# A four-layer transformer on eight cores: the look-up of quantised weights is spread otherwise over the stages that carry it

## The chip, the cores and the metric

One Trainium2 chip, all eight cores, each with its own two of the sixteen sequences and no traffic between them. The metric is the device time of one execution in microseconds, that of the slowest core. Below, PE is TensorE, DVE VectorE, ACT ScalarE, POOL GpSimd and SP SyncE.

## The reference

The input is 16 sequences of 256 tokens by 256. Four layers follow, each an attention and a feed-forward network, each with a residual and a layer norm behind it:

```
x = L0_attn_x
x = _layernorm(x + _L0_attn_ref(x, ...), axis=-1)   # a0: 16 heads of 128, one k and v
x = _layernorm(x + _L0_ffn_ref(x, ...), axis=-1)    # f0: fwht, silu(gate) * up, fwht, down
x = _layernorm(x + _L1_attn_ref(x, ...), axis=-1)   # a1: causal, 16 heads of 16
x = _layernorm(x + _L1_ffn_ref(x, ...), axis=-1)    # f1: ternary weights
x = _layernorm(x + _L2_attn_ref(x, ...), axis=-1)   # a2: latent attention
x = _layernorm(x + _L2_ffn_ref(x, ...), axis=-1)    # f2: ternary weights
x = _layernorm(x + _L3_attn_ref(x, ...), axis=-1)   # a3: 32 heads of 8, 8 kv heads
x = _layernorm(x + _L3_ffn_ref(x, ...), axis=-1)    # f3: weights looked up
```

In the last network (f3) each weight is an entry of a table of sixteen, `w = lut[idx]`, for three matrices of 688 by 256.

## The kernel before

One program goes through eleven stages: a0, a stage that folds the Walsh-Hadamard transforms into f0's weights, f0, a1, f1, and so on to f3. An order written out by hand (`order`, with `bring` for exceptions) lists the steps of all stages; each engine plays its part of each step in this order, and semaphores hold it where it needs another engine's result. So every engine's instructions are a fixed queue.

**The look-up** (`LookedUpWeights`) turns f3's indices into weights long before f3. It works in 12 chunks of 128 x 384. Per chunk POOL loads the indices (L592) and makes four compares (L584), ACT takes three absolute values between them (L528), ACT writes eight candidate arrays, here called leaves (L541), DVE merges them pairwise by the compares' bits with seven `copy_predicated` (L563), and POOL stores the result (L610). The work is cut into `self.count = 8 * (len(chunks) + 1) + 4` = 108 steps, eight to a chunk, one leaf in each. Merges lag two steps behind (`LAG`). Some waits close loops: a leaf waits until a merge has freed its buffer (`free`), an absolute value waits for the load of its chunk, the load for the compare of the chunk before.

The steps stand in slots beside the other work of four stages. Before, `LUT_DONE` gave the share of the steps done when a stage ends: 0.35, 0.5, 0.85 and 1.0 of 108, so a0 took steps 0 to 37, f0 38 to 53, a1 54 to 91 and f1 92 to 107. Within a stage `LookUpSpan.due` shares them evenly over the first seven eighths of its slots (`early`): 39 of a0's 44, 14 of f0's 16, 16 of a1's 18, 14 of f1's 16. The last of them stood in a0's slot 38.

**a0** (`wide_stage`) runs two bodies of 16 heads, one per sequence; slots 0 to 21 lie in the first body (which also projects the next sequence's q), 22 to 43 in the second. Per head PE makes scores, DVE their maxima (L2509), PE turns four heads' maxima at a time, DVE copies them to a row (L2469), PE makes the transposed scores and adds this row (L2313, L2319), ACT exponentiates, PE multiplies by v (L2335), DVE divides (L2526). The slots 5 to 22 also hold twelve sums of absolute values on DVE (L373).

**The fold** (`fold_stage`) stands within the second body. DVE scales the down matrix (L1060), then POOL makes five pairs, each a sum and a difference of 128 x 1024: down1, down2, down4, act, mul (L1010 and L1011). Each works on the result of the one before, but mul only waits for PE's eighth fold matmul (L1027). PE's folds 0 to 7 use down4, 8 to 11 act, 12 to 15 mul. In the order, down1 stands between slots 25 and 26, down2 between 28 and 29, down4 between 30 and 31, act between 33 and 34, and mul between 37 and 38.

## Time and profile before

| | |
|---|---|
| Median of 3 runs | 592.08 us (591.6 to 592.59) |
| The profiled execution's own time | 594.87 us |
| Span of its slowest core, core 4 | 593.1 us (the eight: 583.5 to 593.1) |
| PE busy | 82% of the span |
| DVE busy | 74% |
| ACT busy | 50% |
| POOL busy | 29% |

The page gives for each engine how long it was busy, and the timeline gives each instruction's start, duration, the idle time of its engine ahead of it and what ended that. Times below are of core 4. On it a0's first body ends and the second begins near 104 us, f0's own slots run from 184 to 214, a1's from 234 to 298, f1's stage from 303 to 345. f2, a feed-forward stage of twelve slots without look-up, runs from 432 to 458, and 490 to 540 is the middle of a3, an attention without look-up.

### The profile page before, as it was taken

Reading aid. Unit: us, or ns where it says so; the run is one execution under the profiler, and the core shown is the slowest. Engines: PE = TensorE matmul, PEld = TensorE weight load, DVE = VectorE, ACT = ScalarE, POOL = GpSimd, SP = SyncE. Lnnn points to the kernel's source line nnn. Section 1 sums busy time; section 2 is a strip of 40 time slices with the busy share of each in tenths; the row PEclk is TensorE's granted clock in tenths of the full one; section 3 lists DMA queues with packets and bytes.
Section 4 is the critical chain, followed back from the end, with each engine's and each line's share of the span. In section 5 each row is a group of like instructions: output and inputs, shape, how many; then the busy total and the mean of one; then the engine's idle time right before and its main releaser. Section 6 shows DMA issues by size and latency. Waiting matters only on the chain.

```text
span 593.1 us, 9242 instructions; the slowest of 8 cores (583.5 to 593.1 us)
## 1 busy us (share of the span) xinstructions
PE 483.9 (82%) x3418; PEld 412.3 (70%) x3418; DVE 436.6 (74%) x783; ACT 295.6 (50%) x535; POOL 174.5 (29%) x167
## 2 busy tenths in 40 slices
PE   2797999989699987687678759798488778998894
PEld 2786999879588986565468647687477645555793
DVE  3685889998656778998937876799857776664543
ACT  2462655546245865599946721000035356676531
POOL 0121203595500373633511159137002310000101
PEclk9998999989799998879888996999699899999998
DMA  8478321000001220112102110010001100200001
GB/s 236 150 190 229 107 77 54 2 14 15 27 1 31 71 86 13 62 63 64 62 14 68 41 67 1 27 55 27 1 4 43 55 8 20 80 1 1 1 2 36
DMA packets 12428, 31.23 MB, mean 53 GB/s; under 512 B 2400, under 2 KB 4832, under 8 KB 12000
## 3 DMA queue, kind: packets, MB, share of 16 engines
q1 hardware_dynamic: 10560, 25.27, 14.6%
q0 software_dynamic: 1536, 4.72, 2.2%
q10 hardware_dynamic: 288, 0.66, 0.4%
q8 instruction: 28, 0.46, 0.3%
q14 instruction: 16, 0.13, 0.1%
HBM read 27.75 MB, written 2.88 MB: 52 GB/s over the span
## 4 chain that ended last, share of the span: by engine, by line
PE 49%; DVE 28%; ACT 9%; issue 8%; DMA 3%; POOL 2%; DVEq 0%; POOLq 0%; SPq 0%; ACTq 0%
PE banks L849 9%; DVE all_lut_buffers L563 5%; PE banks L867 4%; PE banks L2335 4%; PE banks L2366 3%; PE banks L2252 3%; ACT a_probs L1535 3%; PE banks L1450 3%; PE banks L2313 2%; PE banks L1422 2%; PE banks L1833 2%; PE banks L1398 2%; PE banks L1371 2%; DVE a_big L1998 2%; DVE all_shared L1953 2%
## 5 line engine op out<-in xcount | busy, mean ns | idle before, releaser
L584 POOL TENSOR_SCALAR all_lut_bit<-all_lut_buffers 128x384 uint8<-128x384 bf16 (+1 forms) x36 | 43.5, 1208 | 110.3 <-DVE all_lut_buffers L563 75.1
L541 ACT ACTIVATE all_lut_buffers<-all_lut_low_bit,all_lut,all_lut_steps 128x384 f32<-128x384 bf16 x96 | 66.0, 704 | 6.7 <-DVE all_lut_buffers L563 6.7
L563 DVE COPY_PREDICATED all_lut_buffers<-all_lut_bit,all_lut_buffers 128x384 f32<-128x384 uint8 x84 | 66.4, 790 | 2.7 <-ACT all_lut_buffers L541 1.5
L709 POOL TENSOR_TENSOR all_rstd<-all_mean_var,all_eps 128x2 f32<-128x2 f32 x16 | 3.3, 208 | 200.8 <-DVE all_mean_var L699 195.8
L1535 ACT ACTIVATE a_probs<-banks 128x1024 f32<-128x1024 f32 (+1 forms) x48 | 45.8, 956 | 16.0 <-PE banks L1422 12.5
L1618 DVE TENSOR_REDUCE a_q_pad<-banks 128x4 f32<-128x1024 f32 x32 | 38.7, 1222 | 13.8 <-PE banks L1398 13.7
L849 PE MATMUL banks<-all_xT,f_act 128*128 128x256 f32 x280 | 45.6, 295 | 2.5 <-DVE all_xT L759 2.5
L849 PE MATMUL banks<-all_xT,f_mul 128*128 128x256 f32 x280 | 43.6, 287 | 0.0
L849 PEld LDWEIGHTS banks<-all_xT,f_act 128*128 128x128 f32 x280 | 38.6, 196 | 3.8 <-DVE all_xT L759 3.6
L1398 PE MATMUL banks<-a_kT,a_qT 128*128 128x512 f32 x96 | 36.0, 448 | 6.4 <-DVE a_q_pad L1616 5.7
L849 PEld LDWEIGHTS banks<-all_xT,f_mul 128*128 128x128 f32 x280 | 38.6, 195 | 0.0
L867 PE MATMUL banks<-f_down,f_h 128*128 128x256 f32 (+2 forms) x184 | 30.7, 295 | 9.1 <-DVE f_h L921 9.1
L2435 ACT ACTIVATE a_probs<-banks 128x512 f32<-128x512 f32 x32 | 19.1, 596 | 37.6 <-PE banks L2319 37.5
L2335 PE MATMUL banks<-a_v,a_probs 128*128 128x130 f32 x256 | 35.9, 285 | 2.2 <-DVE a_o L2526 2.2
L2335 PEld LDWEIGHTS banks<-a_v,a_probs 128*128 128x128 f32 x256 | 33.9, 201 | 5.1 <-issue 4.4
L2252 PE MATMUL banks<-all_xT,a_q 128*128 128x256 f32 x192 | 33.0, 315 | 3.3 <-DVE a_q L278 3.2
L867 PEld LDWEIGHTS banks<-f_down,f_h 128*128 128x128 f32 (+2 forms) x184 | 24.8, 191 | 12.4 <-DVE f_h L921 11.6
L2252 PEld LDWEIGHTS banks<-all_xT,a_q 128*128 128x128 f32 x192 | 27.8, 211 | 3.9 <-DVE a_q L278 3.5
L2426 ACT ACTIVATE a_qT<-banks,a_biases 128x256 fp32r<-128x256 f32 x32 | 15.2, 474 | 28.5 <-PE banks L2252 28.5
L1859 PE MATMUL banks<-all_ident,a_big 128*128 128x128 f32 x128 | 19.2, 323 | 12.4 <-DVE a_big L1998 12.4
L2366 PE MATMUL banks<-a_out,a_oT 128*128 128x256 f32 x192 | 27.3, 292 | 2.0 <-DVE a_oT L2459 2.0
L2313 PE MATMUL banks<-a_qT,a_kT 128*128 128x256 f32 x192 | 28.7, 286 | 0.0
(230 smaller groups left out, 1236.9 us busy)
## 6 DMA issues: line engine op xcount, KB each, us to landing
all_shared<-in_a_q SPq DMA_DIRECT2D x4, 512.0 KB, 10.6
a__26112_54<-in_a_out SPq DMA_DIRECT2D x3, 512.0 KB, 12.0
...
a__26112_54<-in_f_act SPq DMA_DIRECT2D x2, 512.0 KB, 9.4
a__26112_54<-in_f_mul SPq DMA_DIRECT2D x2, 512.0 KB, 7.7
a__26112_54<-in_f_down SPq DMA_DIRECT2D x2, 512.0 KB, 4.1
```

The costliest lines, as they stand in the source:

```text
L541: self.nc.scalar.activation(self.leaf(c, v), self.low_bit[:, c % 2], ACT.Identity, scale=self.steps[:, v:v + 1], bias=self.lut[:, 2 * v:2 ...
L563: dve.copy_predicated(to, self.bit[:, c % 2, 3 - bit], of).then_inc(self.merged, 1)
L584: pool.tensor_scalar(to, of, self.THRESHOLDS[k], None, ALU.is_ge).then_inc(self.compared, 1)
L849: last = pe.matmul(pH(n)[:, side], weights[:, wp, c, m * P:(m + 1) * P], turned.xT[:, b, xp, c], start=side == 0 and c == 0 and (wp, xp) = ...
L867: last = pe.matmul(pD(b)[:, t], h[rows, hp, n % H_RING, t * P:(t + 1) * P], w["down"][rows, wp, m], start=m == 0 and t == 0 and (wp, hp) = ...
L1398: last = pe.matmul(of_tile(p, t), qT[:, s, b, t * P:(t + 1) * P], two_alone(s, kb, first)[:, :, start:end], start=True, stop=not causal, s ...
L1535: nc.scalar.activation(probs[:, p % PROB_PAIRS], home_T(p)[:, :, 0:WIDTH], ACT.Exp, scale=scale).then_inc(probs_ready, 1)
L1618: dve.tensor_reduce(to, pS[p % 2][:].rearrange("p t (j q) -> p t j q", j=2), AX.X, ALU.max, negate=True).then_inc(max_ready, 1)
L2252: last = pe.matmul(out, weights[:, wp, c], xT[:, par, xp, c], start=c == 0 and wp == xp == HI, stop=c == DC - 1 and wp == LO)
L2313: pe.matmul(pST[h % 2][:, t], kT[:, par, kp, t * P:(t + 1) * P], qT[:, qp, h], start=t == 0 and kp == qp == HI, stop=False, skip_group_che ...
L2335: last = pe.matmul(pV[:, t, 0:V_COLS], probs[:, h % WIDE_PROBS, kt, t * P:(t + 1) * P], v[:, par, kt], start=t == 0 and kt == 0, stop=kt = ...
L2366: last = pe.matmul(pOut[:, t], oT[:, op, h // 2 % 2, n, t * P:(t + 1) * P], w["out"][:, wp, head], start=head == 0 and t == 0 and op == wp ...
```

## The change

`LUT_DONE` becomes numbers of steps, and a0 gets a list of the slots that may hold look-up steps:

```diff
-    def begin(self, fraction):
-
-        at, self.until = self.until, round(fraction * self.count)
-        return LookUpSpan(self, at, self.until)
+    def begin(self, until, open_slots=None):
+
+        at, self.until = self.until, until
+        return LookUpSpan(self, at, self.until, open_slots)
...
-        return [divmod(self.at + n, 8) for n in share(slot, early(slots), self.until - self.at)] if slot < early(slots) else []
+        chosen = list(self.open_slots or range(early(slots)))
+        if slot not in chosen:
+            return []
+        return [divmod(self.at + n, 8) for n in share(chosen.index(slot), len(chosen), self.until - self.at)]
...
-LUT_DONE = {"a0": 0.35, "f0": 0.5, "a1": 0.85, "f1": 1.0}
+LUT_DONE = {"a0": 58, "f0": 86, "a1": 136, "f1": 188}
+A0_LUT_SLOTS = (*range(25), *range(31, 34), *range(38, 44))
...
-                                   beside=Beside(lut.begin(LUT_DONE["a0"]), sums), load_ahead=(load_out, load_fold, sums.load))
+                                   beside=Beside(lut.begin(LUT_DONE["a0"], A0_LUT_SLOTS), sums), load_ahead=(load_out, load_fold, sums.load))
```

There are still 108 steps that do anything; a step from 108 on falls behind the last chunk and issues nothing. So the real shares are: a0 58 steps (38 before), f0 28 (16), a1 22 (38), f1 none (16). a1's 50 numbers are spread over 16 slots, and its 22 real ones stand in the first eight. No instruction is added or taken away; counted from the order:

| stretch | leaves, before to after | absolute values | merges | compares |
|---|---|---|---|---|
| a0 slots 0 to 9 | 1 to 9 | 4 to 7 | 0 to 4 | 5 to 9 |
| a0 slots 10 to 24 | 15 to 25 | 5 to 9 | 11 to 24 | 7 to 13 |
| a0 slots 25 to 30 | 6 to 0 | 3 to 0 | 6 to 0 | 4 to 0 |
| a0 slots 31 to 37 | 7 to 5 | 3 to 2 | 5 to 3 | 3 to 2 |
| a0 slots 38 to 43 | 1 to 11 | 0 to 4 | 2 to 11 | 1 to 6 |
| f0 | 16 to 28 | 6 to 11 | 14 to 24 | 8 to 14 |
| a1 slots 0 to 6 | 16 to 18 | 6 to 3 | 14 to 18 | 8 to 4 |
| a1 slots 7 to 17 | 22 to 0 | 8 to 0 | 19 to 0 | 11 to 0 |
| f1 | 12 to 0 | 1 to 0 | 13 to 0 | 1 to 0 |

POOL's queue around the fold's last three pairs (`fold_two` and `fold_one` are the fold's buffers, `all_shared` holds the raw act and mul matrices), before:

```order
L1010 TENSOR_TENSOR fold_two_68<-fold_one_67 128x1024
L1011 TENSOR_TENSOR fold_two_68<-fold_one_67 128x1024
L592 DMA all_lut_buffers<-in_f_mul 128x384
L584 TENSOR_SCALAR all_lut_bit<-all_lut_buffers 128x384
L1010 TENSOR_TENSOR fold_one_67<-all_shared 128x1024
L1011 TENSOR_TENSOR fold_one_67<-all_shared 128x1024
L584 TENSOR_SCALAR all_lut_bit<-all_lut_buffers 128x384 x2
L610 DMA looked_up_act<-all_lut_buffers 128x384
L1010 TENSOR_TENSOR fold_two_68<-all_shared 128x1024
L1011 TENSOR_TENSOR fold_two_68<-all_shared 128x1024
L584 TENSOR_SCALAR all_lut_low_bit<-all_lut_folded 128x384
```

The same place now (code lines are three later):

```order
L1013 TENSOR_TENSOR fold_two_68<-fold_one_67 128x1024
L1014 TENSOR_TENSOR fold_two_68<-fold_one_67 128x1024
L584 TENSOR_SCALAR all_lut_bit<-all_lut_buffers 128x384
L610 DMA looked_up_act<-all_lut_buffers 128x384
L584 TENSOR_SCALAR all_lut_low_bit<-all_lut_folded 128x384
L592 DMA all_lut_buffers<-in_f_mul 128x384
L1013 TENSOR_TENSOR fold_one_67<-all_shared 128x1024
L1014 TENSOR_TENSOR fold_one_67<-all_shared 128x1024
L1013 TENSOR_TENSOR fold_two_68<-all_shared 128x1024
L1014 TENSOR_TENSOR fold_two_68<-all_shared 128x1024
L584 TENSOR_SCALAR all_lut_bit<-all_lut_buffers 128x384 x3
```

The compares and the store between act and mul are gone, and mul now stands straight behind act.

DVE's queue around slot 38, between the last fold on down (`a_qT` with the fold's factors) and the first on act, before:

```order
L2526 TENSOR_TENSOR a_o_64<-banks,a_inv_sum_63 128x256
L1067 SCALAR_TENSOR_TENSOR a_qT_55<-banks,all_f_factors,a_qT_55 128x256
L563 COPY_PREDICATED all_lut_buffers<-all_lut_bit,all_lut_buffers 128x384 x2
L2469 CAST a_max_row_62<-banks 128x256
L1067 SCALAR_TENSOR_TENSOR f_act_65<-banks,all_f_factors,f_act_65 128x512
```

And now:

```order
L2529 TENSOR_TENSOR a_o_64<-banks,a_inv_sum_63 128x256
L1070 SCALAR_TENSOR_TENSOR a_qT_55<-banks,all_f_factors,a_qT_55 128x256
L563 COPY_PREDICATED all_lut_buffers<-all_lut_bit,all_lut_buffers 128x384
L2472 CAST a_max_row_62<-banks 128x256
L563 COPY_PREDICATED all_lut_buffers<-all_lut_bit,all_lut_buffers 128x384 x3
L1070 SCALAR_TENSOR_TENSOR f_act_65<-banks,all_f_factors,f_act_65 128x512
```

One merge instead of two stands ahead of the copy of the maxima's row, and three more stand behind it.

ACT's queue in the middle of f0 (L886 is the activation, L894 the rounded half of h), before:

```order
L886 ACTIVATE f_acted_76<-banks,all_f_factors 128x256
L894 CAST f_h_78<-f_h_24896_77 128x256
L541 ACTIVATE all_lut_buffers<-all_lut_low_bit,all_lut,all_lut_steps 128x384
L528 ACTIVATE all_lut_folded<-all_lut_buffers,all_lut_fold_bias 128x384
L541 ACTIVATE all_lut_buffers<-all_lut_low_bit,all_lut,all_lut_steps 128x384
L886 ACTIVATE f_acted_76<-banks,all_f_factors 128x256
L894 CAST f_h_78<-f_h_24896_77 128x256
L541 ACTIVATE all_lut_buffers<-all_lut_low_bit,all_lut,all_lut_steps 128x384
```

And now:

```order
L889 ACTIVATE f_acted_76<-banks,all_f_factors 128x256
L897 CAST f_h_78<-f_h_24896_77 128x256
L541 ACTIVATE all_lut_buffers<-all_lut_low_bit,all_lut,all_lut_steps 128x384 x2
L889 ACTIVATE f_acted_76<-banks,all_f_factors 128x256
L897 CAST f_h_78<-f_h_24896_77 128x256
L541 ACTIVATE all_lut_buffers<-all_lut_low_bit,all_lut,all_lut_steps 128x384
L528 ACTIVATE all_lut_buffers<-all_lut_buffers,all_lut_fold_bias 128x384
L541 ACTIVATE all_lut_buffers<-all_lut_low_bit,all_lut,all_lut_steps 128x384
```

Every slot now carries two leaves, where nearly every one carried one.

## Rows read from the trace of the kernel before

**Rows 1.** The page's first part: busy microseconds, share of the span, instructions

```profile
PE 483.9 (82%) x3418; PEld 412.3 (70%) x3418; DVE 436.6 (74%) x783; ACT 295.6 (50%) x535; POOL 174.5 (29%) x167
```

**Rows 2.** Busy by stretch: length, PE, PEld, DVE, ACT, POOL, clock, DMA, GB/s

```profile
55.00:104.00 49.00, 48.51 (x410) 48.18 (x410) 40.83 (x87) 28.87 (x54) 9.79 (x10) 0.98 0.28 84
104.00:156.30 52.30, 42.78 (x334) 41.08 (x332) 47.37 (x74) 25.81 (x50) 38.00 (x26) 0.96 0.04 13
156.30:181.00 24.70, 23.30 (x131) 17.97 (x132) 11.18 (x22) 9.93 (x16) 0.40 (x1) 0.88 0.03 9
183.90:213.90 30.00, 28.66 (x240) 28.36 (x240) 25.01 (x65) 22.55 (x48) 11.39 (x13) 1.00 0.17 51
234.40:262.60 28.20, 21.13 (x120) 16.38 (x120) 27.17 (x43) 21.57 (x38) 13.35 (x12) 0.82 0.16 52
262.00:298.00 36.00, 27.53 (x242) 19.94 (x241) 31.75 (x55) 34.35 (x60) 18.19 (x20) 0.95 0.19 63
303.00:345.00 42.00, 33.36 (x232) 30.68 (x232) 30.99 (x75) 26.27 (x56) 7.74 (x12) 0.88 0.16 49
432.40:458.40 26.00, 22.51 (x178) 21.00 (x177) 16.05 (x42) 9.70 (x28) 3.79 (x7) 1.00 0.10 26
490.00:540.00 50.00, 45.12 (x337) 26.09 (x335) 33.70 (x43) 35.00 (x45) 0.00 (x0) 1.00 0.08 25
```

**Rows 3.** Look-up instructions: count, shortest/median/longest ns, first and last start

```profile
L541 ACT ACTIVATE all_lut_buffers<-all_lut_low_bit,all_lut,all_lut_steps x96: 691/705/727, 59.0 to 334.1; 128x384 f32<-128x384 bf16 x96
L563 DVE COPY_PREDICATED all_lut_buffers<-all_lut_bit,all_lut_buffers x84: 574/595/5146, 67.6 to 340.0; 128x384 f32<-128x384 uint8 x84
L528 ACT ACTIVATE all_lut_buffers<-all_lut_buffers,all_lut_fold_bias x24: 598/604/633, 32.2 to 294.2; 128x384 bf16<-128x384 int32 x12, 128x384 bf16<-128x384 bf16 x12
```

**Rows 4.** VectorE in order of time: start, us, line, idle before

```profile
50.59 1.22 DVE L373 TENSOR_REDUCE all_absolute_sums<-a__26112_54 128x1 f32<-128x1024 f32 x1 [3.52 <-DMA a__26112_54<-in_f_act]
...
103.99 2.29 DVE L1060 TENSOR_TENSOR fold_one<-all_shared,all_f_factors 128x2048 f32<-128x2048 f32 x1
108.72 1.85 DVE L563 COPY_PREDICATED all_lut_buffers<-all_lut_bit,all_lut_buffers 128x384 f32<-128x384 uint8 x3
...
115.56 1.58 DVE L563 COPY_PREDICATED all_lut_buffers<-all_lut_bit,all_lut_buffers 128x384 f32<-128x384 uint8 x1
...
121.39 5.96 DVE L563 COPY_PREDICATED all_lut_buffers<-all_lut_bit,all_lut_buffers 128x384 f32<-128x384 uint8 x2
...
130.16 3.37 DVE L563 COPY_PREDICATED all_lut_buffers<-all_lut_bit,all_lut_buffers 128x384 f32<-128x384 uint8 x1
...
143.56 1.13 DVE L563 COPY_PREDICATED all_lut_buffers<-all_lut_bit,all_lut_buffers 128x384 f32<-128x384 uint8 x1
...
150.00 5.92 DVE L563 COPY_PREDICATED all_lut_buffers<-all_lut_bit,all_lut_buffers 128x384 f32<-128x384 uint8 x2
```

**Rows 5.** GpSimd in order of time, two pairs of the fold's sums

```profile
120.98 2.40 POOL L1010 TENSOR_TENSOR fold_one<-fold_two 128x1024 f32<-128x1024 f32 x1
123.33 2.38 POOL L1011 TENSOR_TENSOR fold_one<-fold_two 128x1024 f32<-128x1024 f32 x1
...
150.03 2.37 POOL L1010 TENSOR_TENSOR fold_two<-all_shared 128x1024 f32<-128x1024 f32 x1
152.35 2.34 POOL L1011 TENSOR_TENSOR fold_two<-all_shared 128x1024 f32<-128x1024 f32 x1
```

**Rows 6.** TensorE in order of time, its two long waits on VectorE

```profile
128.06 0.67 PE L2299 MATMUL banks<-a_kT,a_qT 128*128 128x256 f32 x2 [2.96 <-DVE a_neg_max L2509]
...
156.28 0.80 PE L2319 MATMUL banks<-a_max_row,all_pick_row 128*128 128x256 f32 x2 [4.94 <-DVE a_max_row L2469]
```

**Rows 7.** ScalarE in order of time, causal attention

```profile
233.95 1.91 ACT L541 ACTIVATE all_lut_buffers<-all_lut_low_bit,all_lut,all_lut_steps 128x384 f32<-128x384 bf16 x3
...
266.89 0.62 ACT L528 ACTIVATE all_lut_buffers<-all_lut_buffers,all_lut_fold_bias 128x384 bf16<-128x384 int32 x1 [0.27 <-DMA all_lut_buffers<-in_f_down]
```

**Rows 8.** GpSimd in order of time, the same chunk of the look-up

```profile
258.40 3.65 POOL L584 TENSOR_SCALAR all_lut_bit<-all_lut_buffers 128x384 uint8<-128x384 int32 x3 [9.02 <-DVE all_lut_buffers L563]
```

More of the change, by code:

```diff
@@ L618, with __init__ @@
 class LookUpSpan(Preparation):
-    def __init__(self, look_up, at, until):
-        self.look_up, self.at, self.until = look_up, at, until
+    def __init__(self, look_up, at, until, open_slots):
+        self.look_up, self.at, self.until, self.open_slots = look_up, at, until, open_slots
     def due(self, slot, slots):
-        return [divmod(self.at + n, 8) for n in share(slot, early(slots), self.until - self.at)] if slot < early(slots) else []
+        chosen = list(self.open_slots or range(early(slots)))
+        if slot not in chosen:
+            return []
+        return [divmod(self.at + n, 8) for n in share(chosen.index(slot), len(chosen), self.until - self.at)]
     def scalar(self, act, slot, slots):
```

## The prediction

> **What bounds the kernel now.** I read the page's first part, then the busy time by stretch, then the timelines where a stretch has idle time. PE has the most work, 483.9 us of 593.1 [rows 1], but the stages differ [rows 2]. In a0's first body (55 to 104) PE is busy 48.51 us of 49: it sets the pace, with DVE at 40.83. In the second body up to 156.3 PE is busy 42.78 of 52.3 and DVE 47.37. In f0 (183.9 to 213.9) PE sets the pace again, 28.66 of 30, DVE 25.01, ACT 22.55. In a1 PE waits: DVE is busy 27.17 of 28.2 in its first seven slots, ACT 34.35 of 36 in the rest. In f1 (303 to 345) no engine is full: PE 33.36 of 42.
>
> DVE's fullness in the second body isn't all work. A merge takes 595 ns in the median but up to 5146 [rows 3], and three in a row take 1.85 us [rows 4]. The two from 121.39 take 5.96, the one at 130.16 takes 3.37, the two from 150.00 take 5.92. Each lies over a pair of POOL's fold sums: 120.98 to 125.71 and 150.03 to 154.69 [rows 5]; both blocks, of two merges each, end 1.6 and 1.2 us behind the pair, a merge's own time and 0.6 to 1.0 us more. With the smaller ones at 115.56 (1.58) and 143.56 (1.13) the six rows exceed 595 ns a merge by 1.0, 4.8, 2.8, 0.5 and 4.7, in all 13.8 us. PE waits for DVE behind two of them, 2.96 us at 128.06 and 4.94 at 156.28 [rows 6]; behind the 3.37 us block it has no such wait. After each wait the granted clock is lower: a mean of 0.96 over 52.3 us is 2.1 us lost, 0.88 over 24.7 is 3.0 [rows 2].
>
> **The parts and their sum.** No instruction is added; what counts is where each stands. Prices: a merge 0.62 us in a row of three [rows 4], a leaf 0.64 in a row of three (1.91) [rows 7] to 0.70 alone, an absolute value 0.60 [rows 3].
>
> 1. a0, opening. A chunk's load is now issued earlier, into a busy DMA. In this stretch DVE stands 3.52 us waiting for a transfer at 50.59 anyway [rows 4], and what ACT waits for its load ahead of that is hidden up to that size. 0; without this cover up to +3.5.
>
> 2. a0, slots 5 to 24 (54 to 104): 17 more merges (28 for 11) are 17 x 0.62 = 10.5 us on DVE. 40.83 + 10.5 = 51.4 us in a stretch of 49: DVE passes PE as the bound. The fullest DVE row, a1's 27.17 of 28.2, is 96% [rows 2]; 51.4 / 0.96 = 53.5. ACT gets 18 leaves and 7 absolute values, 16 us on 28.87, and stays below. Bounds: 0, if the burst falls in PE's shadow, and +7. I take +4.5.
>
> 3. a0, slots 25 to 37. The six merges of slots 25 to 30 go, and with them the blocks at 115.56 and 121.39. PE's 2.96 us and the 2.1 us of clock behind it go: -5. Slot 31 now has one merge, and down4's pair may stand over it; POOL no longer waits for compares, so down4 runs some microseconds earlier, next to slot 31. A block of the size of 3.37 cost PE nothing. Bounds: -6.5 and -1. I take -5.
>
> 4. a0, slot 38. Here the list doesn't keep away from the sums. mul waits for PE's eighth fold matmul, and slot 38 follows DVE's work on that same fold, so the two stand side by side whatever the pace. Before, slot 38's merges and mul began within 0.03 us. Now POOL has nothing between act and mul, so mul starts up to a microsecond ahead, and one merge stands before the copy of the maxima's row that PE waits for. The pair takes 4.7 us [rows 5], mul's head start of up to a microsecond comes off, and 0.6 is added behind it: about 4.5 us instead of 5.92. PE's 4.94 become 3.5; the low clock behind stays. I take -1.4. Bounds: 0, and -7.9 (4.94 and 3.0) if nothing is left of the block.
>
> 5. a0, slots 38 to 43: 9 more merges (5.6 us), 10 leaves (6.4) and 4 absolute values (2.4) where DVE is busy 11.18 of 24.7 and ACT 9.93 [rows 2]. There is room, but the exponentials and the folds' halves queue behind them and PE is 94% busy. Bounds 0 and +4; I take +1.5.
>
> 6. f0: 12 leaves and 5 absolute values are 7.7 + 3.0 = 10.7 on ACT, 22.55 + 10.7 = 33.3 in a stretch of 30; 10 merges are 6.2 on DVE, 31.2. ACT becomes the bound. Its fullest row is 34.35 of 36, 95%: 33.3 / 0.95 = 35.0, so +5. Bounds: +1.2 (DVE's 31.2 alone) and +10.
>
> 7. a1, slots 0 to 6: 4 more merges, 2.5 us on the DVE that is 96% busy: +2.5. Bounds 0 and +5.
>
> 8. a1, the rest: 19 merges (11.8 us of DVE's 31.75), 22 leaves and 8 absolute values (18.9 us of ACT's 34.35) go. PE is left as the fullest with 27.53 of 36. Scores, maxima, exponentials and values still wait for one another, as they do in a3, which has no look-up and where PE is busy 45.12 of 50 [rows 2], 90%. At 90% the 27.53 take 30.5: -5.5. Bounds 0 and -8, PE nearly full.
>
> 9. f1: 13 merges and 12 leaves go. f2, the same stage without look-up, has PE busy 22.51 of 26, 87% [rows 2]. At 87% f1's 33.36 take 38.3: -3.7. Bounds 0 and -8.
>
> Sum: 4.5 - 5 - 1.4 + 1.5 + 5 + 2.5 - 5.5 - 3.7 = -2.1. The profiled execution took 594.87 us, 1.8 more than its span and 2.8 more than the median of 592.08; none of the difference lies in these terms, so I set the sum against the median: 590.0.
>
> A page bears on terms 3 and 4. Rows 4 and 5 show merges held over a whole pair, sum and difference. The Trainium skill ("SBUF — State Buffer", section "SBUF: two separate sides") says that VectorE instructions with two SBUF inputs and GpSimd instructions that read SBUF take an exclusive lock on a shared port pair for one instruction, the other waiting until it ends. By it a merge would be let in between the sum and the difference, and slot 38's block would be some 2.4 us shorter. The trace shows both: the merge at 143.56 came through in 1.13, the three large blocks didn't.
>
> **The rivals.**
>
> A. The forecast: costs in a0 and f0 and gains in a0, a1 and f1 nearly cancel, with a little left over; 590, own range 585 to 595. Chance 0.38.
>
> B. Slower: f0 is paced by the look-up's own loop. In a1 a chunk's first compare starts at 258.40 [rows 8] and the next chunk's first absolute value at 266.89, held by its load [rows 7]: 8.5 us. f0 has one chunk in four slots, 4 x 30/14 = 8.6 us. As long as a chunk takes under 10 us (four slots of the forecast's 35) term 6 holds; above it every further microsecond costs 3.5. a1 took 28.2 us for 17 steps, 1.66 a step; at that pace f0's 28 steps take 46.5, +16.5 instead of +5: 601.5. Against it: in a1 DVE and ACT were full anyway. Chance 0.22.
>
> C. a1 and f1 were held by the look-up alone: terms 8 and 9 at -8 each, 583.2. For it: ACT at 95% in a1, half of it the look-up's. Against: f1 has no full engine. Chance 0.17.
>
> D. a1 and f1 don't gain, their own chains setting the pace: terms 8 and 9 at 0, 599.2. For it: f1's idle time on every engine. Chance 0.13.
>
> E. The merge of slot 38 gets in between mul's two instructions, or ahead of them: 2.4 us less block and no low clock behind it, 590.0 - 2.4 - 3.0 = 584.6. For it 143.56; against it three blocks that lasted the pair. Chance 0.10.
>
> **The numbers.** 0.2% (1.2 us) is about what a measurement of this kernel can tell from no change. No change reaches from 590.9 to 593.3. Of A's 0.38, 0.20 lie below that, 0.10 in it and 0.08 above. Faster: these 0.20, C and E, 0.47; same: 0.10 and the low ends of B and D, 0.15; slower: the rest, 0.38. Range: from below C's 583 to B's 601.5, which leaves out half of B and the far tails: 580 to 601.
>
> **What would show it.** Term 2: DVE above 93% in the last 45 us of a0's first body, PE below 97%, and the body 3 to 6 us longer. Term 3: no merge over 2 us while down1 and down2 run. Term 4: one merge of 3.5 to 5 us ahead of the cast of the maxima's row, and a wait of PE of some 3.5 us behind it. Term 6: f0's 14 slots in about 35 us with ACT busy over 90%. Term 8: ACT at half its share from slot 7 on, some 31 us for the 36. Term 9: 38 us for the 42. Most likely to be wrong are terms 6, 8 and 9, each with 8 us between its bounds, and with them the sign.

## The result and the profile after

The changed kernel takes 588.13 us (median of 4 runs, 587.83 to 588.68), the kernel before beside it 592.34 (4 runs, 591.6 to 593.49): ratio 0.9928, 95% interval 0.991 to 0.9947. The forecast was 590.0. The profiled execution took 587.96 us. In some executions, whatever the kernel, some of the cores or all of them show a lower granted clock and take longer (613.3 us for the profiled one of the moved normalisation, whose cores had 0.80 to 0.86, and 616.61 for one of two with thin leaves on the changed kernel), and the ratios leave these out. The slowest core of the profiled execution is core 7; the rows below are of core 4, as those of before, where nothing else is said.

The page's first part (core 7), as in [rows 1]:

```profile
span 586.2 us, 9242 instructions; the slowest of 8 cores (580.3 to 586.2 us)
PE 477.1 (81%) x3418; PEld 406.9 (69%) x3418; DVE 432.7 (74%) x783; ACT 295.0 (50%) x535; POOL 176.4 (30%) x167
```

Busy time by stretch, columns as in [rows 2]. The rows are, in turn: the first body's slots 5 to 24; the second body up to slot 39; the rest of a0; f0's slots 0 to 13; a1's pairs 0 to 7; a1 from there to 7 us behind pair 15; and f1.

```profile
54.20:108.60 54.40, 51.34 (x430) 50.16 (x430) 50.70 (x104) 38.21 (x71) 21.48 (x23) 1.00 0.31 91
108.60:158.20 49.60, 43.19 (x329) 40.77 (x328) 38.90 (x66) 21.25 (x40) 33.52 (x20) 0.97 0.03 9
158.20:178.20 20.00, 17.10 (x109) 13.27 (x108) 14.70 (x29) 14.35 (x25) 7.51 (x8) 1.00 0.07 21
184.30:218.30 34.00, 30.37 (x239) 28.54 (x237) 29.62 (x73) 31.46 (x65) 18.98 (x21) 1.00 0.23 68
238.80:269.90 31.10, 21.39 (x130) 16.47 (x130) 28.61 (x48) 23.12 (x39) 8.71 (x8) 0.84 0.13 47
269.90:296.20 26.30, 24.37 (x251) 18.68 (x250) 20.86 (x37) 17.59 (x27) 0.54 (x1) 1.00 0.14 49
299.50:335.60 36.10, 31.65 (x232) 28.98 (x232) 23.35 (x62) 18.33 (x43) 4.67 (x9) 0.91 0.22 62
```

Against [rows 2], a0's first body is 5.4 us longer and f0 4.0, both with more work on DVE and ACT. a1's first part is 2.9 longer, the rest of a1 9.7 shorter (26.3 for 36.0), f1 5.9 shorter (36.1 for 42.0). In the second body DVE's busy time fell from 47.37 to 38.90.

VectorE in order of time, where [rows 4] showed its blocks:

```profile
128.14 2.29 DVE L563 COPY_PREDICATED all_lut_buffers<-all_lut_bit,all_lut_buffers 128x384 f32<-128x384 uint8 x1
...
134.25 0.41 DVE L2472 CAST a_max_row<-banks 128x256 fp32r<-128x256 f32 x1
134.58 4.89 DVE L723 TENSOR_SCALAR all_x_all<-all_z,all_mean_var,all_rstd 128x256 f32<-128x256 f32 x2
139.39 0.68 DVE L2512 TENSOR_REDUCE a_neg_max<-banks 128x2 f32<-128x512 f32 x1
...
153.75 2.09 DVE L563 COPY_PREDICATED all_lut_buffers<-all_lut_bit,all_lut_buffers 128x384 f32<-128x384 uint8 x1
155.73 0.41 DVE L2472 CAST a_max_row<-banks 128x256 fp32r<-128x256 f32 x1
156.06 3.73 DVE L563 COPY_PREDICATED all_lut_buffers<-all_lut_bit,all_lut_buffers 128x384 f32<-128x384 uint8 x3
```

GpSimd in order of time, as in [rows 5]: the pair of act and the pair of mul, each with what stands ahead of it:

```profile
133.60 0.60 POOL L592 DMA_DIRECT2D all_lut_buffers<-in_f_mul  x1
134.23 2.40 POOL L1013 TENSOR_TENSOR fold_one<-all_shared 128x1024 f32<-128x1024 f32 x1
136.60 2.40 POOL L1014 TENSOR_TENSOR fold_one<-all_shared 128x1024 f32<-128x1024 f32 x1
152.94 2.44 POOL L1013 TENSOR_TENSOR fold_two<-all_shared 128x1024 f32<-128x1024 f32 x1 [13.95 <-PE banks L1030]
155.34 2.74 POOL L1014 TENSOR_TENSOR fold_two<-all_shared 128x1024 f32<-128x1024 f32 x1
```

TensorE's waits on VectorE in this stretch, as in [rows 6]:

```profile
140.22 0.47 PE L2302 MATMUL banks<-a_kT,a_qT 128*128 128x256 f32 x2 [2.80 <-DVE a_neg_max L2512]
...
156.19 0.51 PE L2322 MATMUL banks<-a_max_row,all_pick_row 128*128 128x256 f32 x2 [1.05 <-DVE a_max_row L2472]
...
162.30 1.13 PE L1030 MATMUL banks<-fold_one,all_f_H 128*128 128x512 f32 x2 [1.61 <-DVE f_act L1070]
```

ScalarE ahead of the last of these waits, a leaf that needs a merge done before it may write:

```profile
159.19 0.71 ACT L541 ACTIVATE all_lut_buffers<-all_lut_low_bit,all_lut,all_lut_steps 128x384 f32<-128x384 bf16 x1 [2.61 <-DVE all_lut_buffers L563]
```

The blocks at down1 and down2 are gone and down4 holds one merge to 2.29 us. But a new one stands at 134.58. It isn't a merge: act's pair holds the first normalisation of the layer norm (L723, a tensor_scalar from SBUF to SBUF of 0.41 us in the median; the row holds its two instructions) for 4.57 us, and the maximum behind it comes late for PE, by 2.80 us. Before, PE lost 2.96 us at 128.06 [rows 6]. So a loss of the same size came back 12 us later.

On core 7 the same pair catches a merge of slot 32, ahead of the maxima's row. VectorE, then TensorE, of core 7:

```profile
132.39 7.05 DVE L563 COPY_PREDICATED all_lut_buffers<-all_lut_bit,all_lut_buffers 128x384 f32<-128x384 uint8 x2
...
140.26 0.41 DVE L2472 CAST a_max_row<-banks 128x256 fp32r<-128x256 f32 x1
```

```profile
140.73 0.80 PE L2322 MATMUL banks<-a_max_row,all_pick_row 128*128 128x256 f32 x2 [5.96 <-DVE a_max_row L2472]
```

That core is 3.7 us behind the next one and alone sets the kernel's time in this execution. The catch isn't all that parts the cores: up to the sixth head's division the eight cores already lie 2.7 us apart here (56.9 to 59.6) and 5.5 in the kernel before (54.1 to 59.6), whose slowest core, core 4, is the one at 59.6.

For the experiments I read each trace by the same landmarks: the sixth head's division, the scaling of down, folds 7 and 8, a0's last division, f0's slots 0 and 15, a1's pairs 0, 7 and 15, f1's slots 0, 3 and 15. Each number is the median over the eight cores, in us:

```
                     first   scale to  fold   to a0's  f0     a1 pairs  a1 pairs  a1 to  f1
                     body    fold 7    7 to 8 end      0-15   0-7       7-15      f1     3-15
before               44.4    45.6      9.9    18.1     34.7   28.1      28.4      19.6   27.2
changed              49.9    44.6      8.2    16.7     39.0   31.1      19.2      16.8   21.7
shares alone         48.4    57.2      8.8    17.9     38.9   31.1      19.2      17.3   21.7
list alone           45.8    44.6      5.3    17.1     34.7   27.9      28.4      19.8   26.7
only a1/f1 shares    44.4    45.7      9.9    18.1     34.7   34.1      36.9      19.4   21.7
changed, thin merges 44.5    44.2      7.0    15.5     37.3   26.9      20.5      16.4   21.7
changed, thin leaves 49.2    42.9      7.8    16.2     37.0   30.8      18.6      17.2   21.7
before, thin merges  43.4    42.6      8.9    17.6     33.4   25.7      26.4      21.2   22.5
before, thin leaves  44.4    45.6      10.0   18.1     34.7   27.9      28.0      18.0   26.0
before, both thin    43.4    42.6      9.0    17.1     33.4   25.0      23.4      19.6   22.2
12 in a1, 10 in f1   50.7    43.1      8.2    16.7     39.5   21.0      20.2      17.6   23.9
act pair clear       51.7    39.1      9.7    18.3     39.2   31.1      19.2      16.4   21.7
all three edits      49.4    39.1      5.3    15.9     40.0   25.9      20.9      16.4   23.4
```

### The profile page after: what moved, and what is told of

Its sections match the earlier page's. It is cut to its first block, busy times and chain, and to the rows that moved or that the text cites. A ratio compares the mean times of both kernels' runs of the same rounds, so it can differ in the third digit from the quotient of the medians.

```text
span 586.2 us, 9242 instructions; the slowest of 8 cores (580.3 to 586.2 us)
## 1 busy us (share of the span) xinstructions
PE 477.1 (81%) x3418; PEld 406.9 (69%) x3418; DVE 432.7 (74%) x783; ACT 295.0 (50%) x535; POOL 176.4 (30%) x167
## 4 chain that ended last, share of the span: by engine, by line
PE 42%; DVE 26%; ACT 11%; issue 10%; POOL 5%; DMA 4%; SPq 0%; DVEq 0%; POOLq 0%; ACTq 0%
DVE all_lut_buffers L563 5%; PE banks L852 5%; PE banks L2338 3%; PE banks L1453 3%; PE banks L1374 3%; PE banks L1401 3%; ACT a_probs L1538 3%; PE banks L870 2%; PE banks L1425 2%; PE banks L1862 2%; PE banks L2369 2%; PE banks L1836 2%; DVE all_shared L1956 2%; PE banks L2255 2%; DMA all_shared<-in_a_q 2%
## 5 line engine op out<-in xcount | busy, mean ns | idle before, releaser
L584 POOL TENSOR_SCALAR all_lut_bit<-all_lut_buffers 128x384 uint8<-128x384 bf16 (+1 forms) x36 | 45.2, 1255 | 90.8 <-DVE all_lut_buffers L563 62.0
L563 DVE COPY_PREDICATED all_lut_buffers<-all_lut_bit,all_lut_buffers 128x384 f32<-128x384 uint8 x84 | 62.0, 742 | 1.2
L852 PE MATMUL banks<-all_xT,f_act 128*128 128x256 f32 x280 | 44.8, 291 | 2.9 <-DVE all_xT L762 2.9
L1374 PE MATMUL banks<-all_ident,a_q_pad 128*128 128x128 f32 x128 | 22.0, 302 | 10.2 <-ACT a_qT L1522 8.6
```

The lines of the kernel that those rows point to most:

```text
L563: dve.copy_predicated(to, self.bit[:, c % 2, 3 - bit], of).then_inc(self.merged, 1)
L584: pool.tensor_scalar(to, of, self.THRESHOLDS[k], None, ALU.is_ge).then_inc(self.compared, 1)
L852: last = pe.matmul(pH(n)[:, side], weights[:, wp, c, m * P:(m + 1) * P], turned.xT[:, b, xp, c], start=side == 0 and c == 0 and (wp, xp) = ...
L1374: last = pe.transpose(bank[:, 2 * b + t], pad[:, s, t, (2 * i + b) * P:(2 * i + b + 1) * P], consts["ident"])
```

## The experiments

**The new shares without the list.** Which half of the change carries the gain.

```diff
-                                   beside=Beside(lut.begin(LUT_DONE["a0"], A0_LUT_SLOTS), sums), load_ahead=(load_out, load_fold, sums.load))
+                                   beside=Beside(lut.begin(LUT_DONE["a0"]), sums), load_ahead=(load_out, load_fold, sums.load))
```

> The changed kernel with its shares (58, 86, 108 steps done at the end of a0, f0, a1) but without the list of slots: a0's 58 steps stand evenly in its first 39 slots. Theory (the list is worth about what the second body lost to merges held by the fold's sums, less what the denser first body costs): the stretch from DVE's scaling of the down matrix to the last division of a0, 73.6 us before and 69.5 in the changed kernel by the median core, is 74 to 77 us; the first body is 1 to 2 us shorter than in the changed kernel; in all 591 to 594. Rival (the list brings nothing, the shares do it all): 587 to 589, and that stretch at 69 to 71.

Measured: 600.43 us (5 runs, 598.52 to 605.57), ratio 1.0161 [1.0121, 1.0201]. The table shows where: 57.2 us from the scaling to fold 7. Core 4's row of that stretch and PE's longest waits in it and behind it:

```profile
106.80:164.00 57.20, 45.58 (x323) 43.49 (x322) 44.30 (x76) 29.85 (x58) 38.85 (x27) 0.88 0.06 19
```

```profile
121.66 0.80 PE L2322 MATMUL banks<-a_max_row,all_pick_row 128*128 128x256 f32 x2 [4.73 <-DVE a_max_row L2472]
146.27 0.79 PE L2322 MATMUL banks<-a_max_row,all_pick_row 128*128 128x256 f32 x2 [6.00 <-DVE a_max_row L2472]
169.48 0.80 PE L2322 MATMUL banks<-a_max_row,all_pick_row 128*128 128x256 f32 x2 [4.30 <-DVE a_max_row L2472]
```

With 58 steps spread over all slots PE waits three times for the maxima's row, and the granted clock is 0.88. So with these shares the list is worth 12 us (the median core takes 594.2 for 581.8 us in the profiled executions). The rival is refuted; the theory had the sign, but its 74 to 77 us from the scaling to a0's last division came to 83.9, and its 591 to 594 in all to 600.43.

**The list without the new shares.**

```diff
-LUT_DONE = {"a0": 58, "f0": 86, "a1": 136, "f1": 188}
+LUT_DONE = {"a0": 38, "f0": 54, "a1": 92, "f1": 108}
```

> The changed kernel with the list of slots but the old shares (38, 54, 92, 108). Theory: the first body gets 28 steps instead of 22 and grows by 1 to 2 us, not by 7; the second body is at 69 to 71 us; f0, a1 and f1 take as long as before; in all 589 to 591. Rival (the first body's cost comes from the list's clustering, not from the number of steps): first body 5 us longer, in all 594.

Measured: 588.19 us (10 runs, 586.53 to 590.89), ratio 0.9951 [0.993, 0.9972]. That is the changed kernel's time within the intervals, and the first body grew by 1.4 us, as the theory said; the scaling to a0's last division came to 67.0, below its 69 to 71. So the list alone carries the gain. On top of the list the new shares cost 2.4 us in a0's opening, 4.1 in the first body, 2.9 between folds 7 and 8 and 4.3 in f0, 3.2 in a1's first pairs, and save 12.2 in the rest of a1 and 5.0 in f1: they are nearly a draw, 16.9 us against 17.2.

**a1 and f1 with 54 and 0 steps, all else as before.** Here the shares of a0 and f0 and all slots of a0 are those of the kernel before. The edit is against the changed kernel.

```diff
-LUT_DONE = {"a0": 58, "f0": 86, "a1": 136, "f1": 188}
+LUT_DONE = {"a0": 38, "f0": 54, "a1": 108, "f1": 108}
...
-                                   beside=Beside(lut.begin(LUT_DONE["a0"], A0_LUT_SLOTS), sums), load_ahead=(load_out, load_fold, sums.load))
+                                   beside=Beside(lut.begin(LUT_DONE["a0"]), sums), load_ahead=(load_out, load_fold, sums.load))
```

> The kernel before with only the last steps moved: a0 and f0 keep 38 and 16 steps, a1 takes all 54 that are left, f1 none. Theory (a1's length follows from the work that the look-up puts on ACT and DVE there): f1 is 6 us shorter as in the changed kernel, a1 10 to 14 us longer than before; in all 595 to 600. Rival 1 (a1 is paced by the look-up's own loop, 1.66 us a step): a1 26 us longer, in all 610. Rival 2 (a1 has room): a1 3 us longer, in all 589.

Measured: 599.25 us (4 runs, 598.31 to 600.84), ratio 1.0138 [1.0117, 1.0159]. Sixteen more steps cost a1's pairs 0 to 15 6.0 and 8.5 us, 0.9 us a step and a little over the 10 to 14 us expected (rival 1 had 26, rival 2 had 3); taken out of f1 they give 5.5, 0.34 a step. What a step costs hangs on how full its stretch is.

**The normalisation behind act's pair.** The changed kernel with the first sequence's normalisation placed later in the order.

```diff
+        bring(order, a0, [("normalise", (0, 0))], (a0, "scoresT", (1, 12)))
```

> The changed kernel with one step moved: the layer norm's scaling of the first sequence, which stands ahead of the scores of head 12 of the second body and is held 4.2 us by the fold's act pair on seven cores, now stands behind the transposed scores of head 12, where that pair has ended. Theory (this block and the low clock behind it ate the gain of the second body): the second body is 3 to 5 us shorter, in all 583 to 586. Rival (the act pair then holds the next thing, a merge or the mul pair, or PE waits for the act pair itself): 587 to 589.

Measured: 587.78 us (11 runs, 580.58 to 613.3), ratio 0.9909 [0.9875, 0.9943]. The time misses the 583 to 586 expected. Only a stretch at a granted clock of 1.00 is read here: cores 2 and 4, the scaling to fold 7:

```profile
105.70:145.80 40.10, 37.56 (x305) 36.26 (x304) 29.45 (x61) 18.78 (x37) 28.88 (x19) 1.00 0.04 11
```

```profile
107.00:147.00 40.00, 37.50 (x303) 36.17 (x303) 29.42 (x60) 18.74 (x37) 28.83 (x19) 1.00 0.04 11
```

40 us instead of 44.6: that is what the held normalisation and the clock behind it had cost. In the changed kernel cores 0, 3 and 5 kept a clock of 1.00 and took 43.1, four others 44.6 to 44.8 at 0.96; so the wait itself is worth 3.1 us and the clock some 1.6 more. On cores 3 and 5 of this run a merge of slot 32 was caught instead, and the stretch took 47.7 and 47.6. Core 3:

```profile
132.59 6.99 DVE L563 COPY_PREDICATED all_lut_buffers<-all_lut_bit,all_lut_buffers 128x384 f32<-128x384 uint8 x2
```

The time is that of the slowest core, so one caught core of eight is enough to lose much of the edit's gain. Over the seven runs that the ratio counts the median core took 578.7 us and the slowest 585.6 (medians); that a catch is what parts them in each is likely, but only the profiled execution shows it.

**Thin merges and thin leaves, on both kernels.** Each copies or writes 8 columns, with counts and waits unchanged; the four expectations say what each leaves out. One line each:

```diff
-        dve.copy_predicated(to, self.bit[:, c % 2, 3 - bit], of).then_inc(self.merged, 1)
+        dve.copy_predicated(to[:, 0:8], self.bit[:, c % 2, 3 - bit, 0:8], of[:, 0:8]).then_inc(self.merged, 1)
```

```diff
-        self.nc.scalar.activation(self.leaf(c, v), self.low_bit[:, c % 2], ACT.Identity, scale=self.steps[:, v:v + 1],
+        n = self.CHUNK if v == 0 or (c == 0 and v in (1, 2, 3, 4)) else 8
+        self.nc.scalar.activation(self.leaf(c, v)[:, 0:n], self.low_bit[:, c % 2, 0:n], ACT.Identity, scale=self.steps[:, v:v + 1],
```

> The changed kernel, each merge of the look-up copying 8 of its columns (384 or 256) instead of all; 84 merges and every wait stay. It leaves out most of the merged values, so the later weights are not those of the reference. A merge should fall from about 0.6 us to about 0.1. Read by stretch, as medians over the cores. Theory M (VectorE's merges set the pace of a0's first body and of a1's first half): the first body from the fifth head's division to the first column-sum scaling goes from 49.9 us back to 44.4 or less, a1's pairs 0 to 7 from 31.1 to 27 or less, f0's slots 3 to 13 stay within 1 us of 27.2, because ScalarE paces them. Rival L (the look-up's own loop over GpSimd, ScalarE and VectorE paces f0): a chunk's loop gets 7 x 0.5 = 3.5 us shorter, so f0's 27.2 falls by 3 us or more. Rival S (the first body is slowed by ScalarE's leaves or by its loads): the first body stays above 48.

> The changed kernel, each leaf of the look-up on ScalarE written 8 columns wide, but for the first leaf of each chunk and four of the first chunk; the number of leaves and every wait stay. It leaves out most of the leaves' values. A leaf falls from 0.64 to 0.70 us to about 0.2. Theory M: a0's first body stays within 1.5 us of 49.9, f0's slots 3 to 13 go from 27.2 back to 23.5 to 24.5 (ScalarE was their bound), a1's pairs 0 to 7 stay at 30 or more. Rival S: the first body falls below 47. Rival L: f0 falls by 3 us as well, so it is the pair of this run and the thin-merge run that tells: a loop gets shorter in both, ScalarE's bound only in this one.

How much thinner they became, from the look-up's groups (count, shortest/median/longest ns), the merges first, then the leaves:

```profile
L563 DVE COPY_PREDICATED all_lut_buffers<-all_lut_bit,all_lut_buffers x84: 108/169/2119, 51.0 to 254.7; 128x8 f32<-128x8 uint8 x84
```

```profile
L542 ACT ACTIVATE all_lut_buffers<-all_lut_low_bit,all_lut,all_lut_steps x96: 377/386/709, 41.5 to 261.1; 128x8 f32<-128x8 bf16 x80, 128x384 f32<-128x384 bf16 x16
```

A thin merge takes 0.17 us instead of 0.60; a thin leaf still takes 0.39 instead of 0.70 (I had expected 0.2), so the second is the weaker test. On the changed kernel thin merges took the first body from 49.9 to 44.5 and a1's pairs 0 to 7 from 31.1 to 26.9; thin leaves left both (49.2, 30.8). VectorE's merges pace these two, as theory M had it. The core 4 rows of the first body with thin merges, and of f0's slots 3 to 13 with thin leaves:

```profile
56.80:101.40 44.60, 44.03 (x378) 43.83 (x378) 36.56 (x95) 35.31 (x66) 18.15 (x19) 1.00 0.31 93
```

```profile
187.00:212.10 25.10, 23.46 (x184) 22.24 (x184) 23.05 (x57) 20.10 (x52) 14.28 (x16) 1.00 0.29 84
```

In the first PE is full again (44.03 of 44.60). In f0 thin leaves give 2.2 us of slots 3 to 13 (to 25.0, where theory M had 23.5 to 24.5), thin merges 1.0; over slots 0 to 15 it is 2.0 and 1.7. So ScalarE is the first bound in the middle of f0, but not the only one there, and no run shows a loop that paces it (rival L wanted 3 us from either). Times: 570.91 us with thin merges, 581.84 with thin leaves.

> The kernel before, each merge copying 8 columns only. It leaves out most of the merged values. It tells what a1's second half (pairs 7 to 15: 28.4 us before, 19.2 changed) and f1's slots (3 to 15: 27.2 before, 21.7 changed) gained from in the change, which took 19 merges and 22 leaves from the one and 13 and 12 from the other. Theory V (VectorE's merges held them): a1's second half falls to 22 us or less, f1's to 24 or less. Rival A (ScalarE's leaves did): both stay within 2 us of 28.4 and 27.2. The fold's stretch with its blocks falls by less than 2 us of 45.6, since a merge held by GpSimd's sums waits however few columns it copies.

> The kernel before, each leaf 8 columns wide but for the first of a chunk and four of the first chunk. It leaves out most of the leaves' values. Theory V: a1's second half stays within 3 us of 28.4, f1's slots within 2 us of 27.2. Rival A: a1's second half falls to 22 us or less and f1's to 24 or less. If either run gives only part, leaves and merges hold these stretches together, in one chain from compare to leaf to merge.

> The kernel before, with merges and leaves both 8 columns wide (but for the first leaf of a chunk and four of the first chunk); it leaves out most of the merged and the leaves' values. Thin merges alone took 2.0 us off a1's second half (28.4) and thin leaves alone 0.3, where the change took 9.2 off it. Theory T (two engines are nearly full there, VectorE at 25.5 and ScalarE at 27.1 of 28.2 us, and each alone keeps the pace): with both thin the second half falls to 22 us or less, f1's slots 3 to 15 to 22.5. Rival W (the steps cost by their waits, each a chain from compare to leaf to merge in the queues of the attention, however short): it stays at 25 or more.

The core 4 rows of a1's pairs 7 to 15: thin merges, thin leaves, both thin.

```profile
248.70:275.10 26.40, 21.09 (x195) 15.38 (x194) 19.46 (x46) 26.04 (x47) 13.42 (x14) 1.00 0.22 72
```

```profile
257.90:285.30 27.40, 21.55 (x202) 16.10 (x200) 25.98 (x46) 21.81 (x47) 14.34 (x16) 1.00 0.27 82
```

```profile
249.90:273.40 23.50, 20.86 (x200) 15.95 (x198) 19.51 (x47) 21.69 (x46) 13.69 (x14) 1.00 0.25 82
```

With thin merges ACT is full, 26.04 of 26.40. With thin leaves DVE is, 25.98 of 27.40. Neither theory V nor rival A held alone: two engines were nearly full side by side, and thinning one uncovers the other. With both thin the stretch takes 23.4, between theory T's 22 and rival W's 25. The leaves' remaining 0.39 us keep ACT at 21.69 of 23.5, which speaks for T, but the change itself came to 19.2: what the waits between the engines add isn't settled. The stretch of the fold's blocks (scaling to fold 7) fell by 3.0 us with thin merges, not by under 2. In f1 thin merges alone give 4.7 of the change's 5.5 us and thin leaves 1.2: VectorE's merges held f1, though DVE was busy 30.99 of 42 us there [rows 2]. Times, one run each: 579.86 and 591.47 beside 594.27 of before, and 572.14 beside 594.72 of before on another chip.

**Twelve steps in a1 and ten in f1.** In the changed kernel a1 took 22 steps, all in its first eight slots, since its span was laid out for 50 of which only 22 exist; f1 took none.

```diff
-LUT_DONE = {"a0": 58, "f0": 86, "a1": 136, "f1": 188}
+LUT_DONE = {"a0": 58, "f0": 86, "a1": 98, "f1": 108}
```

> The changed kernel with the shares 58, 86, 98, 108: a1 takes 12 steps, over all its early slots, where it took 22 in the first eight, and f1 takes 10 where it had none. Theory P (a step costs by how full its stretch is: in a1's first half VectorE is busy 28.6 of 31.1 us, in f1 no engine is over 94%): a1's pairs 0 to 7 fall from 31.1 to 24 to 27 us, pairs 7 to 15 rise from 19.2 to 21 to 23, f1's slots 3 to 15 rise from 21.7 to 23 to 25; 2 to 4 us faster than the changed kernel, 584 to 586. Rival Q (a step costs the same 0.4 to 0.6 us everywhere): the sum stays within 1 us and the time at 588.

Measured: 583.8 us (4 runs, 582.15 to 586.71) against 594.72 of before on that chip, ratio 0.9815 [0.9781, 0.985]. Core 4, a1's pairs 0 to 7, 7 to 15, f1's slots 3 to 15:

```profile
241.30:262.30 21.00, 16.64 (x120) 12.76 (x120) 20.23 (x33) 13.81 (x24) 4.80 (x5) 1.00 0.20 60
262.30:282.50 20.20, 19.81 (x198) 15.74 (x197) 19.54 (x36) 16.38 (x27) 3.67 (x4) 1.00 0.19 63
...
306.50:330.50 24.00, 20.33 (x154) 18.73 (x155) 19.15 (x46) 14.71 (x35) 3.72 (x7) 1.00 0.29 82
```

The first pairs fell by 10.1 us, more than theory P's 4 to 7; the granted clock there rose from 0.84 to 1.00 as well, which P had left out; the others rose by 1.0 and 2.2. DVE is now busy 96%, 97% and 80% of the three, where it was 92%, 90% and 72%: the room in the second and third is used.

**Act's pair cleared.** The changed kernel with its shares, without slots 31 to 33 in the list, and with the normalisation moved as above.

```diff
-A0_LUT_SLOTS = (*range(25), *range(31, 34), *range(38, 44))
+A0_LUT_SLOTS = (*range(25), *range(38, 44))
...
+        bring(order, a0, [("normalise", (0, 0))], (a0, "scoresT", (1, 12)))
```

> The changed kernel with two of the three edits of the run before alone: no look-up steps in slots 31 to 33, and the first sequence's normalisation behind the act sums. Slot 38 and the shares 58, 86, 136 stay, so 58 steps stand in 31 slots. Theory B (the gain of the second body was given back because the act sums held the normalisation for 4.2 us, or on one core a merge, and down4's difference a merge for 1.8): the stretch from the first column-sum scaling to the eighth fold falls from 44.6 to 39 to 40 us on every core, that behind it stays at 8.2, the spread of the cores falls below 5 us; a0's first body, with five steps more, takes up to 2 us of it back. 583 to 585 where the changed kernel took 588. Rival N (what the shorter stretch showed in the run before came from slot 38 and from the smaller share): the stretch stays above 43 and the time at 587 or more.

Measured: 588.46 us (10 runs, 586.95 to 597.22), ratio 0.9934 [0.99, 0.9968]: no faster than the changed kernel. Core 4, the scaling to fold 7 and fold 7 to 8, then PE's wait behind it:

```profile
112.70:151.90 39.20, 37.49 (x308) 36.57 (x308) 26.37 (x58) 14.99 (x30) 21.44 (x13) 1.00 0.01 1
151.90:161.60 9.70, 6.26 (x42) 4.84 (x40) 6.96 (x9) 4.05 (x8) 7.41 (x5) 1.00 0.08 20
```

```profile
162.39 2.08 PE L1030 MATMUL banks<-fold_one,all_f_H 128*128 128x512 f32 x2 [3.17 <-DVE f_act L1070]
```

The stretch fell to 39.1 on all eight cores, 5.5 us, as theory B said. But the steps taken out went into the first body (+1.8), slot 38's part rose from 8.2 to 9.7, where PE waits 3.17 us for the fold's result (1.61 in the changed kernel), and the rest of a0 by 1.6, where the granted clock is 0.91 on seven cores (1.00 in the changed kernel). The expected 583 to 585 was wrong: the gain was given back behind mul's pair, and not by a merge. VectorE stood idle 2.67 us ahead of its half of the fold, for ScalarE's half, and on all eight cores ScalarE was held 5.5 to 5.7 us by the load of the look-up's next chunk. Without slots 31 to 33 this load stands behind mul's pair on GpSimd, where the changed kernel issued it at 133.60, ahead of act's:

```profile
156.50 0.63 POOL L592 DMA_DIRECT2D all_lut_buffers<-in_f_mul  x1
159.28 0.61 ACT L528 ACTIVATE all_lut_buffers<-all_lut_buffers,all_lut_fold_bias 128x384 bf16<-128x384 int32 x1 [5.65 <-DMA all_lut_buffers<-in_f_mul]
```

The cores didn't draw together either: the slowest still lies 4.2 us above the median one, with no merge caught at act's pair.

**Three edits together.** Act's pair cleared, slot 38 out of the list as well, and shares of 52, 28, 14 and 14 steps.

```diff
-LUT_DONE = {"a0": 58, "f0": 86, "a1": 136, "f1": 188}
-A0_LUT_SLOTS = (*range(25), *range(31, 34), *range(38, 44))
+LUT_DONE = {"a0": 52, "f0": 80, "a1": 94, "f1": 108}
+A0_LUT_SLOTS = (*range(25), *range(39, 44))
...
+        bring(order, a0, [("normalise", (0, 0))], (a0, "scoresT", (1, 12)))
```

> The changed kernel with three edits: the look-up's slots in the first attention are 0 to 24 and 39 to 43 (without 31 to 33, where the fold's act sums stand, and without 38, where its mul sums do); the normalisation of the first layer norm's first sequence is moved behind the act sums; shares 52, 80, 94, 108. Theory B (what is left of the blocks costs 4 us on VectorE at the act sums, 1.8 at down4 and 2.8 at mul, and the time of the slowest core hangs on which core's merge is caught): the stretch from the first column-sum scaling to the eighth fold falls from 44.6 to 40 us or so, the next from 8.2 to about 5.5, a0's first body is within 1 us of 49.9, a1 and f1 as in the run before; in all 580 us, 577 to 584, and the spread of the eight cores under 5 us. Rival N (PE sets the pace of the second body, VectorE's blocks lie in its shadow): the two stretches fall by less than 2 us in all, 584 to 587.

Measured: 576.89 us (4 runs, 574.53 to 578.48) against 594.72, ratio 0.9705 [0.967, 0.974]. It is the fastest of those that leave nothing out. Core 4, the same two stretches, and its merges:

```profile
107.90:147.00 39.10, 36.76 (x302) 35.84 (x301) 26.31 (x57) 14.95 (x30) 24.65 (x15) 1.00 0.01 2
147.00:152.30 5.30, 5.30 (x37) 4.28 (x36) 4.66 (x5) 3.50 (x6) 5.30 (x3) 1.00 0.00 0
```

```profile
L563 DVE COPY_PREDICATED all_lut_buffers<-all_lut_bit,all_lut_buffers x84: 545/594/1103, 48.2 to 317.9; 128x384 f32<-128x384 uint8 x84
```

No merge takes over 1.1 us, and from fold 7 to 8 PE is busy throughout. The stretches fall by 5.5 and 2.9 us as expected. One thing isn't as expected: a1's pairs 0 to 7 take 25.9 us at a clock of 0.87, where they took 21.0 at 1.00 with 12 steps in a1, and so on all eight cores. Two more steps and the lower clock come together here, and no run parts them. The time is just below the 577 to 584 expected. Over its runs the fastest and the slowest core lie 4.6 us apart in the mean, against 8.6 with the 12 and 10 steps and 7.1 with act's pair alone cleared.

## Why the forecast was near, and where it wasn't

The time fell in the range, and the sign was right, but two large terms were off in opposite directions. Working by the table (medians over the cores):

- **Term 1**, a0's opening, set at 0: the stretch from the first absolute sum to the sixth head's division grew from 8.1 to 9.9 us, and the first sum itself stands 1.0 later, 2.8 in all, inside the bound of 3.5. That is the median core. Core 4, on whose row the cover of 3.52 us was read, came to its sixth division at 58.8 instead of 59.6, so there the 0 held, and the latest core stands at 59.6 both times. Whether the median core's loss is the earlier load or the steps themselves wasn't tried.
- **Term 2**, +4.5: slots 5 to 24 grew by 5.4 on core 4, one more than said. DVE was busy 50.70 of 54.40, 93%, and PE 94%. The thin merges show VectorE as the cause: 49.9 back to 44.5.
- **Term 3**, -5: this step failed. It measured -1.0. The blocks at down1 and down2 went, as said; what failed was the list of what act's pair would meet. The text looked only at merges. GpSimd came to the pair earlier, and the normalisation, behind the merges of slots 31 to 33, now stood across it, held 4.57 us; PE's 2.96 became 2.80, and the clock stayed at 1.00 on three cores only; on four it was 0.96 over the stretch from the scaling to fold 7, as on core 4 before. The stated test ("no merge over 2 us while down1 and down2 run") was met while the gain was lost. Cleared of this, the stretch takes 39.1, 6.5 us less than before, the term's own lower bound.
- **Term 4**, -1.4: folds 7 to 8 measured -1.8, but by other rows. One merge does stand ahead of the maxima's row, but it takes 2.09 us, not 4.5, and PE waits 1.05, not 3.5. It was let in between mul's sum and difference, so the mechanism of rival E is what the trace shows. Its gain didn't come whole, because three more merges (3.73 us) stand behind the cast. A leaf on ScalarE waits 2.61 us for one of them (159.19), the fold's halves behind that leaf come late, and PE waits 1.61 us at 162.30. Without slot 38 the stretch is 5.3.
- **Term 5**, +1.5: -1.4. The merges found room; and on core 4 the clock behind slot 38 is 1.00, where it was 0.88 [rows 2].
- **Term 6**, +5: +4.3 over the 15 slots. ACT was busy 31.46 of 34.00, 93%. Rival B's loop didn't appear.
- **Term 7**, +2.5: +3.0.
- **Term 8**, -5.5: this step failed too. It measured -9.2 and -2.8, 12 us, beyond its bound of -8. The step that failed is "at 90% the 27.53 take 30.5". Two things were off: pairs 7 to 15 run at PE 98% without look-up (18.71 us of 19.10), so a3 was the wrong likeness; and PE's 27.53 us held low clock, 0.95, which became 1.00, so its own work was 24.37.
- **Term 9**, -3.7: -5.5 on slots 3 to 15, -5.9 on core 4's whole stretch. Here PE's share was right (31.65 of 36.1, 88% for 87%); its own work was what was off, 31.65 instead of 33.36, at a clock of 0.91 instead of 0.88. Rival C, with -16 for the two together, comes nearest to the -17.5 measured.

The rest adds -0.8 us (a little ahead of a1, a little back in f2 and later), and the sum is -7.0 for the median core. The two profiled executions differ by as much, 594.87 to 587.96, but before's lay 2.5 us above the median of its runs. Over the executions the slowest core lies some 4 us above the median one with the change and 2.0 to 3.4 before (on three other chips), so part of the median core's gain is lost. In the profiled execution it is the catch on core 7; but the slowest core lies 4.1 us above the median with the list alone and 4.2 with act's pair cleared too, and in their profiled executions no merge was caught at act's pair. So what parts the cores stays open; the opening, above, is part of it.

That the forecast came within 1.9 us of the result is luck. Terms 1, 2 and 3 were 2.8, 1.0 and 4.0 us too hopeful, terms 5, 8 and 9 were 2.9, 6.5 and 1.8 too gloomy, and what these leave, -7.0 for the -2.1 forecast, isn't near. The forecast set its sum against the time of the kernel; this fell by only 4.2 us, since it is that of the slowest core.

## What the runs show of the shared port

Where merges or normalisations overlapped a pair, the traces hold two outcomes. Of the kernel before, GpSimd ahead of act's pair and of mul's; in the first the merge at 143.56 got through in 1.13 us, in the second one was held 5.15 us [rows 3 to 5]:

```profile
140.55 1.16 POOL L584 TENSOR_SCALAR all_lut_bit<-all_lut_buffers 128x384 uint8<-128x384 int32 x1 [6.93 <-DVE all_lut_buffers L563]
141.79 2.44 POOL L1010 TENSOR_TENSOR fold_one<-all_shared 128x1024 f32<-128x1024 f32 x1
144.20 2.75 POOL L1011 TENSOR_TENSOR fold_one<-all_shared 128x1024 f32<-128x1024 f32 x1
...
149.40 0.61 POOL L610 DMA_DIRECT2D looked_up_act<-all_lut_buffers  x1
```

I had not expected that the gap ahead of the sum tells the two apart. Where GpSimd began the sum 0.08 us or more behind its last instruction (141.79; 152.94 of the changed kernel), the VectorE instruction was let in between, and the difference then takes about 2.7 us instead of 2.33 to 2.41 (2.40 to 2.45 where the merge was thin). Where the sum followed within 0.03 us (150.03; 134.23), both the sum and the difference went ahead. Over the cores of all 14 traces, 167 pairs followed closely and held, 123 began with a gap and let in; one place, in the run of the shares alone, followed closely and let in on eight cores (there the sum itself took 2.73 us). These 298 are some 39 places, each repeated over the cores. The kind of instruction ahead sorts them all, the eight too: behind a compare (L584) all 59 were let in; behind a wait of 2.9 us or more all 72; behind a DMA issue or another tensor_tensor without a wait all 167 were held. No run varied this alone, so which of the two it is, the gap or the kind, wasn't tested.

The Trainium skill ("SBUF — State Buffer", section "SBUF: two separate sides") says that whichever of two such instructions starts first has the shared port pair for the whole instruction, and the other is blocked until then. The 131 that were let in agree; in the other 167 the hold lasts both instructions, 4.1 to 5.3 us beyond the held one's own length where it comes early in the sum, and the measurement decides.

A merge that wrote 8 columns was held as long as one of 384 (4.38 us at mul's pair, against 5.15, the difference being its own length and its start), and a tensor_scalar between SBUF tiles was held like a merge. The cast that reads PSUM took its usual 0.41 us beside the start of act's sum (134.25). Lying in SBUF alone isn't what counts: the layer norm's statistics, from SBUF to SBUF, ran beside the sum of down1 in the kernel before at their usual 0.41 to 0.43 us each.

```profile
111.99 2.39 POOL L1010 TENSOR_TENSOR fold_two<-fold_one 128x1024 f32<-128x1024 f32 x1
113.64 0.75 DVE L695 BATCH_NORM_STATS2 all_stats<-all_z 128x6 f32<-128x256 f32 x2
```
